# A graph layer with a mixture of experts: another order of matmuls in the first tiles and in the last three

### What does this kernel compute?

```python
# x (12500, 256), src, dst, edge_weight (212500,), dst sorted
def gnn(x):
    msgs = edge_weight[:, None] * x[src]
    agg = jax.ops.segment_sum(msgs, dst, num_segments=12500)
    h = (1.0 + eps[0]) * x + agg
    return relu(h @ w1 + b1) @ w2 + b2
def ffn(x):
    all_out = experts(x)             # 4 experts, 256 -> 128 -> 64 -> 256
    shared = shared_mlp(x)           # 256 -> 256 -> 128 -> 256
    topv, topi = top_k(softmax(x @ gW + gb), 2)
    return shared + sum(all_out[topi] * softmax(topv))
x = x + gnn(layernorm(x))
x = x + ffn(layernorm(x))
```

### What was edited?

In tiles 2 to 5, slot 1 of TensorE now begins with the edge matmuls, then the third FFN stage, then the transpose of xn2; VectorE forms h2T ahead of xn2 there, and ScalarE copies topwT ahead of the early statistics. In the last three tiles the stages are ordered anew on all three engines.

```diff
--- before.py
+++ after.py
@@ -1052,8 +1052,8 @@
                 if g == 0:
                     node(a_gex2, act, t, 3)
                     node(a_inv2, act, t, 2)
+                    node(a_topwT, act, t, 3)
                     early(act, t, g)
-                    node(a_topwT, act, t, 3)
                 if g == 1:
                     node(a_xn2T, act, t, 2)
                     early(act, t, g)
@@ -1068,8 +1068,8 @@
             def last_tiles():
 
                 a_gex2(act, Z)
+                a_a1(act, B)
                 a_inv2(act, A)
-                a_a1(act, B)
                 a_topwT(act, Z)
                 a_xn2T(act, A)
                 a_inv2(act, B)
@@ -1077,9 +1077,9 @@
                 a_gex(act, A)
                 a_xn2T(act, B)
                 a_gex2(act, A)
+                a_first(act, B)
                 a_s2(act, A)
                 a_h2(act, A)
-                a_first(act, B)
                 a_gex(act, B)
                 a_topwT(act, A)
                 a_gex2(act, B)
@@ -1114,7 +1114,14 @@
                 if g == 0:
                     wait(pe, y_ready, t.n - 3)
                     node(p_l2, pe, t, 2)
-                if g == 1:
+                raw = isinstance(t.n, int) and t.n < RAW
+                if g == 1 and raw:
+                    edge(edge_aggregate, pe, t, g, 0)
+                    wait(pe, x2_ready, t.n - 1)
+                    node(p_third, pe, t, 3)
+                    wait(pe, a1_ready, t.n - 1)
+                    node(p_xn2T, pe, t, 2)
+                elif g == 1:
                     wait(pe, a1_ready, t.n - 1)
                     node(p_xn2T, pe, t, 2)
                     wait(pe, x2_ready, t.n - 1)
@@ -1122,7 +1129,8 @@
                 if g == 2:
                     wait(pe, h2T_ready, t.n - 2)
                     node(p_xnT, pe, t, 1)
-                edge(edge_aggregate, pe, t, g, 0)
+                if not (g == 1 and raw):
+                    edge(edge_aggregate, pe, t, g, 0)
                 if isinstance(t.n, int) and (t.n, g) == (0, 1):
                     centre_pe(pe)
                 if g == 0:
@@ -1147,19 +1155,18 @@
                 p_topwT(pe, Z)
                 pe.wait_ge(h_ready, T)
                 p_h2T(pe, Z)
-                pe.wait_ge(x2_ready, T - 1)
-                p_third(pe, Z)
+                pe.wait_ge(y_ready, T - 3)
+                p_l2(pe, B)
                 pe.wait_ge(a1_ready, T)
                 p_xn2T(pe, A)
-                pe.wait_ge(y_ready, T - 2)
-                p_l2(pe, B)
                 p_first(pe, A)
+                pe.wait_ge(x2_ready, T)
+                p_third(pe, Z)
                 p_xn2T(pe, B)
+                p_first(pe, B)
                 p_second(pe, A)
-                p_first(pe, B)
                 p_topwT(pe, A)
                 p_h2T(pe, A)
-                pe.wait_ge(x2_ready, T)
                 p_third(pe, A)
                 p_second(pe, B)
                 p_topwT(pe, B)
@@ -1243,9 +1250,13 @@
                     node(d_gtop, dve, t, 3)
                     node(d_x2, dve, t, 2)
                     early(dve, J, raw_stats)
+                    raw = isinstance(t.n, int) and t.n < RAW
+                    if raw:
+                        node(d_h2T, dve, t, 3)
                     node(d_xn2, dve, t, 2)
                     early(dve, J, raw_select)
-                    node(d_h2T, dve, t, 3)
+                    if not raw:
+                        node(d_h2T, dve, t, 3)
                 if g == 1:
                     early(dve, J)
                     if isinstance(J, int) and J == 1:
@@ -1269,17 +1280,17 @@
                 d_xb(dve, B)
                 d_xn2(dve, A)
                 d_h2T(dve, Z)
-                d_y(dve, Z)
                 d_x2(dve, B)
                 d_xn2(dve, B)
                 d_gmax(dve, A)
+                d_y(dve, Z)
                 d_gsoft(dve, A)
                 d_gtop(dve, A)
                 d_gmax(dve, B)
                 d_h2T(dve, A)
                 d_gsoft(dve, B)
+                d_y(dve, A)
                 d_gtop(dve, B)
-                d_y(dve, A)
                 d_h2T(dve, B)
                 d_y(dve, B)
 
```

### What does the profiler show before the change?

One profiled execution on the slowest core, in us unless ns is written; L12 is line 12 of the kernel. 1 busy time (PEld: TensorE's weight loads), 2 busy tenths in 40 slices (PEclk: granted clock), 3 DMA queues, 4 the chain that ended last, 5 costly groups with the idle time before them and its releaser, 6 DMA issues.

```text
span 2157.9 us, 47834 instructions
## 1 busy us (share of the span) xinstructions
PE 1877.0 (87%) x13411; PEld 1741.8 (81%) x13411; DVE 1293.5 (60%) x5943; ACT 531.8 (25%) x1812; POOL 1580.6 (73%) x1671
## 2 busy tenths in 40 slices
PE   2778899988988998989889888899898899889988
PEld 2767788888878887878878888888888888888887
DVE  7885666655565656555555555565555565555554
ACT  4443322222221222212121222122222122121223
POOL 7656777777777777777777777777777777777772
PEclk9988999998998999898998998898898899998999
DMA  9943344444444444444444444444444444444441
GB/s 376 334 152 115 110 126 127 126 119 126 121 124 119 126 123 123 126 119 127 119 126 119 126 119 126 119 127 125 121 125 120 119 126 126 119 127 119 126 119 53
DMA packets 129012, 287.42 MB, mean 133 GB/s; under 512 B 32048, under 2 KB 72112, under 8 KB 128976
## 3 DMA queue, kind: packets, MB, share of 16 engines
q0 software_dynamic: 79728, 217.82, 34.9%
q1 hardware_dynamic: 45936, 48.09, 6.8%
q10 hardware_dynamic: 3312, 21.10, 2.6%
HBM read 261.20 MB, written 25.69 MB: 133 GB/s over the span
## 4 chain that ended last, share of the span: by engine, by line
POOL 47%; PE 24%; issue 20%; DVE 4%; DMA 2%; ACT 1%; POOLq 1%; DVEq 0%; ACTq 0%; SPq 0%
POOL rows L282 47%; PE p_agg L605 11%; PE p_C L736 3%; PE p_A L882 2%; DVE bst L360 2%; PE p_B L730 2%; DMA rows<-xn,idx 2%; PE p_A L879 1%; PE p_A L877 1%; PE p_F L653 1%; PE p_D L855 1%; PE p_A L670 1%; DMA agg<-in_x 1%; PE p_F L713 1%; PE p_B L727 1%
## 5 line engine op out<-in xcount | busy, mean ns | idle before, releaser
L282 POOL DMA_INDIRECT rows<-xn,idx x1525 | 1448.7, 950 | 474.0 <-issue 450.7
L605 PEld LDWEIGHTS p_agg<-sel,rows 128*128 128x128 f32 x6644 | 870.2, 212 | 251.5 <-issue 171.3
L605 PE MATMUL p_agg<-sel,rows 128*128 128x64 f32 x6644 | 888.1, 296 | 193.5 <-DMA rows<-xn,idx 102.5
L588 DVE TENSOR_SCALAR sel<-iota_f,relc,wc 128x64 f32<-128x64 f32 x1502 | 365.8, 341 | 43.4 <-DVE grank L813 26.2
L756 ACT ACTIVATE s1T<-p_B,wpk 128x128 f32<-128x128 f32 x196 | 61.4, 364 | 659.8 <-PE p_B L730 659.7
L736 PE MATMUL p_C<-xn2T,wpk 128*128 128x128 f32 x1568 | 206.8, 289 | 0.0
L736 PEld LDWEIGHTS p_C<-xn2T,wpk 128*128 128x128 f32 x1568 | 199.8, 207 | 0.0
L763 ACT ACTIVATE e1T<-p_C,wpk 128x128 f32<-128x128 f32 x392 | 112.0, 368 | 128.0 <-PE p_C L736 128.0
L282 POOL DMA_INDIRECT rows<-in_x,src_i x102 | 97.4, 954 | 47.5 <-issue 29.0
L882 PE MATMUL p_A<-wpk,h2T 128*128 128x256 f32 x392 | 124.7, 450 | 0.0
L730 PE MATMUL p_B<-xn2T,wpk 128*128 128x128 f32 x784 | 123.4, 305 | 0.0
(11 more groups left out here) (112 smaller groups left out, 2200.3 us busy)
## 6 DMA issues: line engine op xcount, KB each, us to landing
rows<-xn,idx POOLq DMA_INDIRECT x1525
xn<-agg ACTq DMA_DIRECT2D x14, 896.0 KB, 5.2
xnt<-xn SPq DMA_DIRECT2D x98, 128.0 KB
xt<-in_x SPq DMA_DIRECT2D x98, 128.0 KB
out<-y SPq DMA_DIRECT2D x98, 128.0 KB
agg<-in_x ACTq DMA_DIRECT2D x9, 896.0 KB, 7.8
agg<-in_x SPq DMA_DIRECT2D x5, 896.0 KB, 12.5
wpk<-in_packed SPq DMA_DIRECT2D x7, 243.0 KB, 16.1
```

The costliest lines, as they stand in the source:

```text
L282: nc.gpsimd.indirect_dma_start(rows[:, st.par, k, :], None, table, bass.IndirectOffsetOnAxis(at, 0)).then_inc(rows_landed[b], 16)
L588: last = nc.vector.tensor_scalar(sel[:, g, n, :], iota_f[:], edge_node_of(st, g, k), edge_weight_of(st, g, k), ALU.is_equal, ALU.mult)
L605: last = nc.tensor.matmul(bank_[:, c * WIN:(c + 1) * WIN], rows[:, st.par, K0[g] + k, c * P:(c + 1) * P], sel[:, g, k, :], start=(k == 0), ...
```

### What were the times without the change?

| | before |
|---|---|
| median of three runs | 2157.02 us |
| profiled execution: its time, its span | 2159.76 us, 2157.9 us |
| TensorE matmul busy | 1877.0 us (87%) |
| GpSimd busy | 1580.6 us (73%) |
| VectorE busy | 1293.5 us (60%) |
| ScalarE busy | 531.8 us (25%) |
| chain of waits: GpSimd gathers, TensorE | 47%, 24% |

### What did the forecast say?

GpSimd was taken to bound nearly the whole run, the TensorE, VectorE and ScalarE loop the early tiles. About 2.9 us in each of tiles 3 to 5 plus 1 in tile 2, near 9.7, taken as 8, gave 2165 us, range 2150 to 2173.

### What happened to the run time?

Run time went up by 0.82%.

| | before | after |
|---|---|---|
| median | 2158.52 us (4 runs: the three of the page before and one more) | 2175.96 us (4 runs, 2172.17 to 2180.03) |
| ratio, 95% interval | | 1.0082 [1.0066, 1.0099] |
| profiled execution: time, span | 2159.76, 2157.9 us | 2172.17, 2170.3 us |
| TensorE, GpSimd busy | 1877.0, 1580.6 us | 1865.3, 1576.5 us |
| start of the 205th gather (first of tile 12) | 290.28 us | 303.39 us |

The change costs 0.82%, about 17 us. It was forecast at 2165 us. The last two rows of the table say where the time went: 13.1 us are lost before tile 12, and 3.0 us behind the last first layer. Between the two, GpSimd gathers without a stop in both kernels.

The account below looks back on a forecast made before the run.

Parts of the forecast that it names:

- What bounds the first tiles: Early tiles: the TensorE, VectorE and ScalarE loop sets the pace; GpSimd idles 2.79 us in tile 4, never regaining the loss.
- 2.9 us a tile for the order: Tiles 3 to 5, slot 1: TensorE waits about 2.1 us longer, and the exposed xn2T copy adds 0.8 us.
- the low clock was taken to last no longer than before: Slot 1: slow matmuls follow the longer wait, edges end about when they do now, near 157 us; only 2.1 + 0.8 added.
- The last three tiles, forecast at about 0: End of the run: second layer of the last tile comes earlier, but the last tile's own chain is no shorter: about 0.
- The rival, 2150 us by an earlier start of the edges: Three early tiles: earlier edges cut GpSimd's wait by 2.1 to 2.5 us each; chance of faster by over 0.2%: 0.21.

Follow-up runs that it names:

- the fitted filler: Changed kernel's new order in tiles 2 to 5 only, plus 22, 23, 20 and 22 useless identity products in TensorE's wait ahead of the edges: 2155.92 us, 0.9994.

### Why was the prediction half right?

The changed kernel took 2175.96 us where 2165 was forecast, outside the range of 2150 to 2173. The direction was right. The loss, 17.4 us, is twice the 8 us of the forecast. In what follows "edges" are the matmuls that sum the gathered rows, and slot 1 is the second of the three groups of work in a tile, the one that was put in a new order in tiles 2 to 5. xn2 is the result of the second normalization; the network and the experts behind it run in three stages.

**What bounds the first tiles: right.** The loop of TensorE, VectorE and ScalarE sets the pace there, and GpSimd never makes up what it loses. The last gather that waits for TensorE in the first tiles starts 13.3 us later than before (254.57 against 241.31 us), and the first gather of tile 12 is still 13.1 us late.

**2.9 us a tile for the order: right in tile 4.** It was reckoned that TensorE would start slot 1 about 2.1 us later, because the selection matrices are finished after xn2, and that the copy of xn2T, hidden till then, would add 0.8 us. After the change, from slot 1 of tile 4 to that of tile 5, the later start cost 2.2 us and the copy 0.6 us. With TensorE fed useless matmuls through its wait in both orders, the new order took 2.8 us longer from tile 3 to 4 and 2.3 us from tile 4 to 5, and 5.6 us in all (0.9994 against 0.9968 of the kernel before), where 8 were forecast. That the 2.8 comes so near to 2.9 is in part luck, as a delay on ScalarE is in it that was not forecast (below).

**The step that failed: the low clock was taken to last no longer than before.** The prediction said that "the matmuls that follow that wait are the slow ones, so the edges would end about when they do now", and then added only 2.1 + 0.8 us. So it had the edges, the third stage and the transpose together run as long as before, with the slow part over when the edges end. The edges did end about there: counted from the transpose of the gate's weights (L848), 12.13 us after the change and 11.77 before. But the third stage and the transpose behind them were still slow. In tile 4 the granted clock was 0.50 from 159.65 to 168.30 us, where before it was 0.50 from 150.20 to 154.40 us. TensorE had waited 5.97 us ahead of the edges (3.80 us ahead of its transpose in the old order). The edges ran at the lower clock for all their length, 5.38 us in place of 3.00, and the third stage as well, 3.52 us; with the wait filled by useless matmuls it took 1.78 us.

The loop from tile 4 to tile 5 grew from 23.78 to 28.70 us. From start to start, the edges took 5.17 in place of 2.84 us, the third stage 3.52 in place of 3.73, and the transpose with its copy 1.10 in place of 0.46. So of the 4.9 us, 2.1 are edges and third stage at the lower clock, which the sum had at nothing, 0.6 the exposed copy, and the remaining 2.2 the later start. Filling the wait with useless matmuls brought the edges to 2.89 us, this loop to 24.3 us, and the kernel with the new order of tiles 2 to 5 alone from 2169.3 to 2155.9 us.

So the main cause of the measured outcome is the new order of tiles 2 to 5: it makes TensorE wait longer ahead of the edges, and the work behind that wait runs at half the clock. Alone it costs 11.4 us (2169.3 against 2157.9), and 5.6 when both orders have their waits filled: roughly half is the order, half the clock. The new lists of the three engines in these tiles were not tried one by one.

The Trainium skill states, in "TensorE: Matmul & The Clock Gate", section "HAM oscillation — how this bites in real kernels", that a wait of TensorE can let its clock fall, so that the work behind each such wait starts at the lower one. The trace agrees: in tiles 3, 4 and 5 the edges behind the wait took 5.38 us each, against 2.89, 3.00 and 3.05 before. In tile 2 they took 5.36 us in both kernels.

**A term that was missing: ScalarE in tile 3.** ScalarE copies xn2T, then normalizes a chunk of rows (3.55 us), then forms s1T. With the copy late, at 138.62 us, the chunk no longer ran beside the edges but held up s1T until 143.26 us. The loop from tile 3 to tile 4 grew by 6.7 us, 1.8 more than the next one. This is read from the trace and was not tried by itself.

**The last three tiles, forecast at about 0: wrong.** The second layer of the last tile did come earlier, as forecast: 1.9 us after the tile's first layer in place of 6.2. But from the last first layer to the last y it took 26.48 us in place of 23.48. The second stage of the last tile but one was moved behind the first stage of the last tile; its copies then queue on ScalarE behind the other tile's, TensorE waits 2.17 us for them, and its next stage runs at the lower clock. The new order of these tiles alone took 2160.3 us (1.0011 of before, interval 1.0001 to 1.0021); with only this step put back it took 2156.1 us (0.9997, 0.9985 to 1.0009). As the intervals touch, the times alone do not show that this step is the cost.

**The rival, 2150 us by an earlier start of the edges:** it did not come. Counted from the transpose of the gate's weights in tile 4, the edges started 6.8 us behind it in place of 8.8, but ended 0.4 us later than before, and the gather that waits for them had stood idle for 5.61 us in place of 2.79.

The sum of what the traces of the changed kernel show is 13.1 + 3.0 = 16.1 us; its median is 17.4 us above the one before, with an interval of 14 to 21 us. The new orders of the first tiles alone and of the last three alone give 11.4 + 2.3 = 13.7 us, within their intervals the same.

### What carries over to other kernels?

Before moving work ahead of a wait, look at what fills that wait now: here a transpose and a dense stage had come after a short wait and took the low clock on themselves, so that the edges behind them ran at full speed. The new order lengthened TensorE's wait and cost twice, once for the wait and once for the work behind it at half the clock; the second cost has to be summed stage by stage, and not as one slow stretch of fixed length. And where each engine runs a fixed list, a copy that comes late also moves everything that stands behind it in its list: look for what waits for that.

### What did the runs show that was not expected?

- Useless matmuls in TensorE's wait made the kernel before faster: 2150.46 us, 0.9968 [0.9955, 0.9981], with 4, 17, 14 and 14 of them in tiles 2 to 5. Twice as many in tiles 3 to 5 took most of that away again (0.9988).
- The clock did not fall in every wait. With the fitted filler, 1.51 us without work ahead of the edges of tile 4 were followed by 2.89 us for the edges; 1.04 us ahead of those of tile 5 by 3.15 us and a third stage at the lower clock (1.60 us for its last product). What made the difference these runs do not show.
- The pace of the gathers differs between executions though nothing holds them up. From the 205th gather to the first of tile 95, 1,411 gathers, the profiled execution of the kernel before took 1254.8 ns each, that of the changed one 1252.0, those of the seven other kernels 1251.1 to 1251.6. That is why the spans of the two profiled executions differ by 12.4 us and not by 16: the 13.1 us at tile 12 shrink to 9.1 us at tile 95, with no cause in the change that the traces show.
